# A new fixed-step schedule for a selective-scan layer on eight cores: more work inside the slots, an all-bank prologue, casting DMAs

**Profiler page.** One profiled execution on the slowest core, in us unless ns is written; L12 is line 12 of the kernel. 1 busy time (PEld: TensorE's weight loads), 2 busy tenths in 40 slices (PEclk: granted clock), 3 DMA queues, 4 the chain that ended last, 5 costly groups with the idle time before them and its releaser, 6 DMA issues.

```text
span 3723.8 us, 37381 instructions; the slowest of 8 cores (3676.3 to 3723.8 us)
## 1 busy us (share of the span) xinstructions
PE 2518.7 (68%) x9861; PEld 982.3 (26%) x10048; DVE 2689.7 (72%) x1473; ACT 2189.3 (59%) x2905; POOL 2398.7 (64%) x760
## 2 busy tenths in 40 slices
PE   5882666757764666767655677667656665559999
PEld 2331222222221222222211223222212221114444
DVE  4111888888886888788866887888889999981111
ACT  5551777777764777677745766766555555541111
POOL 9102777767776777667756777777788888862222
PEclk9996777877886877777877888888778886659999
DMA  6646222232236322332244311212441112115554
GB/s 185 177 134 141 85 83 75 78 88 85 68 78 100 92 86 76 102 99 85 81 90 87 88 46 50 53 49 56 46 83 34 37 39 72 23 49 153 159 158 130
DMA packets 185221, 325.93 MB, mean 88 GB/s; under 512 B 79535, under 2 KB 96303, under 8 KB 181816
## 3 DMA queue, kind: packets, MB, share of 16 engines
q1 hardware_dynamic: 185016, 323.53, 33.3%
HBM read 226.87 MB, written 96.61 MB: 87 GB/s over the span
## 4 chain that ended last, share of the span: by engine, by line
PE 37%; DVE 25%; issue 15%; ACT 10%; DMA 7%; POOL 3%; SPq 2%; another core or an unknown queue 1%; DVEq 1%; ACTq 0%; POOLq 0%
DVE hb L656 22%; PE psf L965 11%; PE psf L1009 6%; PE psf L1142 6%; PE psf L1020 4%; POOL pbf L1198 3%; PE psf L983 3%; PE psf L1128 3%; ACT psf L826 3%; DMA brep<-b_sp 2%; ACT lnf L712 2%; DMA cd_sp<-uc 1%; DMA xb<-x_tm 1%; DMA wst<-wz_t 1%; PE psf L1044 1%
## 5 line engine op out<-in xcount | busy, mean ns | idle before, releaser
L1198 POOL TENSOR_TENSOR pbf<-wu,brep 128x2048 bf16<-128x2048 bf16 x512 | 2085.7, 4076 | 774.3 <-DVE hb L656 699.9
L656 DVE TENSOR_TENSOR_SCAN hb<-psf,hst,pbf 128x1024 bf16<-128x1024 f32 x768 | 1751.6, 2332 | 245.8 <-ACT psf L826 183.7
L826 ACT ACTIVATE psf<-dl,aneg 128x1024 f32<-128x1024 f32 x1024 | 1135.9, 1114 | 677.7 <-DVE hb L656 669.3
L1020 PE MATMUL psf<-hb,idb 128*128 128x512 bf16 x1978 | 716.4, 465 | 1030.3 <-DVE hb L656 820.4
L656 DVE TENSOR_TENSOR_SCAN hb<-psf,pbf 128x1024 bf16<-128x1024 f32 x256 | 570.9, 2273 | 142.3 <-ACT psf L826 119.0
L965 PE MATMUL psf<-xh,win 128*128 128x512 bf16 x2048 | 570.7, 438 | 40.8 <-ACT lnf L712 26.1
L1020 PEld LDWEIGHTS psf<-hb,idb 128*128 128x128 bf16 x2048 | 171.4, 102 | 1467.6 <-issue 1377.3
L1009 PE MATMUL psf<-uc,wdt 128*128 128x512 bf16 x2025 | 523.9, 416 | 5.6 <-ACT bsb L769 4.1
L965 PEld LDWEIGHTS psf<-xh,win 128*128 128x128 bf16 x2048 | 224.4, 111 | 388.8 <-issue 231.9
L1009 PEld LDWEIGHTS psf<-uc,wdt 128*128 128x128 bf16 x2048 | 218.4, 107 | 308.3 <-issue 123.2
L678 DVE TENSOR_TENSOR uc<-psf,uc 128x512 f32<-128x512 f32 x64 | 44.3, 692 | 337.2 <-PE psf L1146 337.2
(11 more groups left out here) (74 smaller groups left out, 1861.9 us busy)
## 6 DMA issues: line engine op xcount, KB each, us to landing
win<-win_sp SPq DMA_DIRECT2D x48, 512.0 KB, 5.2
wdt<-wdt_sp SPq DMA_DIRECT2D x48, 512.0 KB, 6.0
wst<-wz_t SPq DMA_DIRECT2D x40, 512.0 KB, 5.9
sz_sp<-szo SPq DMA_DIRECT2D x128, 128.0 KB, 4.2
brep<-b_sp SPq DMA_DIRECT2D x16, 1024.0 KB, 36.2
szr<-sz_sp SPq DMA_DIRECT2D x64, 256.0 KB, 4.6
yb_sp<-yb SPq DMA_DIRECT2D x64, 256.0 KB, 3.7
brep<-yb_sp SPq DMA_DIRECT2D x32, 512.0 KB, 7.3
```

What stands on the lines that cost most here:

```text
L656: h.tensor_tensor_scan(hb[:, m % 8, :], dab[m % 2], pbf[:, m // 2 % 3, s % 2, :], 0.0 if c == 0 else hst[:, j, s:s + 1], ALU.mult, ALU.add ...
L826: h.activation(dab[m % 2], dl[:, q % 2, :], AF.Exp, scale=aneg[:, q % NJ, s:s + 1]).then_inc(a_da, 1)
L1020: x = h.matmul(yps[:, p * HT:(p + 1) * HT], idb[:], hb[:, m % 8, p * HT:(p + 1) * HT], start=(s == 0), stop=False)
L1198: h.tensor_tensor(pbf[:, m // 2 % 3], wu[:, q % 2, None, :].broadcast_to([128, 2, TS]), brep[:, 2 * k:2 * k + 2, :], ALU.mult).then_inc(g_ ...
```

**Old kernel.**

| | us |
|---|---|
| time, median of 2 runs (lowest to highest) | 3851.56 (3779.88 to 3923.25) |
| the profiled execution, its own time | 3725.51 |
| its span, slowest core | 3723.8 |
| spans of the eight cores | 3676.3 to 3723.8 |
| VectorE busy | 2689.7 (72%) |
| TensorE busy | 2518.7 (68%) |
| GpSimd busy | 2398.7 (64%) |
| ScalarE busy | 2189.3 (59%) |

**Task.**

```python
xn = _layernorm(x)                                   # outer norm
# recurrent branch on xn; it norms a second time
xn2 = _layernorm(xn) * ln_gamma + ln_beta
u, z = split(xn2 @ in_proj_w)                        # 2 x [4096, 2048]
u = silu(causal_depthwise_conv4(u, conv_w) + conv_b)
Bm = (u @ x_proj_w)[..., 16:]                        # [4096, 16]
delta = softplus(u @ dt_proj_w + dt_proj_b)          # [4096, 2048]
A = -exp(A_log)                                      # [2048, 16]
for t in range(4096):                                # per channel, 16 states
    h = h * exp(delta[t][:, None] * A) + (u[t] * delta[t])[:, None] * Bm[t][None, :]
    y[t] = h.sum(-1)
s = ((y + u * D_param) * silu(z)) @ out_proj_w + xn
# gate branch, on the outer norm
g = silu(tanh(xn @ weight @ aux_weight1 @ aux_weight2 + bias))
out = x + s * g
```

**Patch.**

- Prologue: u, the convolution and the transposes of the layer norm get PSUM banks of their own; z of chunk 0 is no longer made there; the B projection and the first half of delta 0 are added up as soon as each block of u is there; 24 instead of 16 tiles are normed (half of the remaining ones go through the slots of chunk 1, normed by ScalarE). The reciprocal root comes from a power on GpSimd instead of Ln and Exp on ScalarE. VectorE instead of ScalarE copies u out of PSUM.
- z of chunk 0 is made in the slots of chunk 0, a second copy of the input being kept in `lnx` for it. SiLU of z is taken in a step of its own, on bf16 data in SBUF.
- The weight products of the gate branch move from chunk 3 to the slots of chunk 2.
- 24 of the 32 output tiles (`OJ`) are made in slots 1 to 15 of chunk 3; 8 stay in the tail, with two instead of four buffers.
- The weights for delta, z of the prologue and the last stage are cast by DMAs that GpSimd issues (`narrow`) and go from DRAM to DRAM; casts on ScalarE are gone.
- Every job beside the steps has a fixed step for each engine (`STEP` with exceptions per chunk); a pair is one step for each half of the 1024 columns, and a step of 16 or more lies in the next slot. The y sum lags the scan by one step and starts in step 6 of a slot. `upre`, `cdg` and the z buffers have two or three copies instead of one.

The diff, cut to its core:

```diff
+LNN = (1, 3, 5, 7, 9, 11, 12, 13)
+LNT = (2, 4, 6, 8, 10, 12, 13, 14)
+NPRE = NT - len(LNT)
+LAG, Y0 = 1, 6
+STEP = {
+    "d": (2, 3), "rl": (4, 5), "ex": (5, 6), "ln": (6, 7), "dd": (7, 8),
+    "e": (8, 9), "eo": (9, 10), "T": (2,), "To": (3, 4), "Tn": (4,),
+    "u": (10, 11), "uo": (11, 12), "z": (12, 13), "zo": (13, 14),
+    "v": (14, 15), "vs": (17,), "es": (17,), "zs": (17,),
+    "m": (8, 9), "mo": (9, 10), "x": (7,), "xo": (9,), "g": (17,), "st": (3,), "rt": (9,), "sh": (8,), "no": (9, 10),
+}
+LAST = {
+    "u": (1, 1), "uo": (2, 2), "v": (3, 3), "vs": (5,), "x": (6,), "xo": (8,),
+    "d": (8, 8), "rl": (10, 11), "ex": (11, 12), "ln": (12, 13),
+    "dd": (13, 14), "e": (15, 16), "eo": (16, 17), "m": (15, 16), "mo": (16, 17),
+    "z": (17, 18), "zo": (18, 19), "zs": (33,),
+}
+MORE = [
+    {"g": (19,)},
+    {"dd": (7, 9), "g": (16,), "sh": (7,), "d": (2, 4), "vs": (16,),
+     "es": (16,), "zs": (16,), "T": (1,)},
+    {"ex": (6, 7), "v": (15, 15)},
+    {"g": (19,), "rl": (4, 6), "ln": (7, 8)}]
+MLAST = [
...
+OJ = {1: 2, 2: 2, 3: 1, 4: 2, 5: 1, 6: 2, 7: 2, 8: 1, 9: 2, 10: 1, 11: 2,
+      12: 2, 13: 1, 14: 2, 15: 1}
+OF, OS = (6, 13), (10, 17)
+OT, OV, OG = (11, 17), ((13, 14), (17, 19)), (21, 27)
+
...
+        xh0 = uc[:, 1, NK:NJ].rearrange("p a (k t) -> p a k t", k=NK)
+        xb = lnx[:, 0:4 * D].bitcast(F32).rearrange("p (n d) -> p n d", n=2)
+        ln_tm = lnx[:, 4 * D:6 * D].rearrange("p (n d) -> p n d", n=2)
+        lnf = lnx[:, 6 * D:8 * D].rearrange("p (n k t) -> p n k t", n=2, k=NK)
+        xs = [xb[:, 0, :], xb[:, 1, :], pbx[:, 0:D], pbx[:, D:2 * D]]
+        xhz = lnx.rearrange("p (a k t) -> p a k t", a=TT, k=NK)
         fbx = dl.rearrange("p a t -> p (a t)")
...
+            def load_xhz():
+                for p in range(2):
+                    filled(h, p, "T", NPRE - 1)
+                h.wait_ge(v_nm, NPRE)
+                h.dma_start(out=lnx[:], in_=xh0.rearrange(
+                    "p a k t -> p (a k t)")).then_inc(d_xhz, 16)
...
+            def norm(n, p):
+                h.wait_ge(v_nr, n - NPRE + 1)
+                filled(h, p, "T", n - 1)
+                i = h.activation(
+                    ln_tm[:, p, :], xb[:, n % 2, :], AF.Identity,
+                    bias=nm[:, n, 1 - p:2 - p], scale=rr[:, n, 1 - p:2 - p])
                 if p:
...
+            for i in range(NJ + 1):
+                if i < NJ:
+                    for p in range(2):
+                        in_proj("u", i, p)
+                if i:
+                    for p in range(2):
+                        conv(i - 1, p)
+                if i == 3:
+                    h.wait_ge(v_xp, 1)
+                    h.wait_ge(d_wdt[0], 16)
+                    for k in range(2):
+                        x_first(k)
+                        dt_first(k)
+                elif i > 3:
+                    x_first(i - 2)
+                    dt_first(i - 2)
+                if i:
+                    tile_t(TT + i - 1)
+            x_first(NJ - 1)
+            dt_first(NJ - 1)
+            dt_proj(0, 1)
             h.wait_ge(g_c, 1)
 
...
+                    for m in sums(q * S + s):
+                        y_sum(m)
+                    for r in due(q, s, "T"):
+                        tile_t(ln_tile(r))
+                    for r in due(q, s, "x"):
+                        for p in range(2):
+                            x_proj(c + 1, p)
+                    for p in range(2):
+                        for r in due(q, s, "e", p):
+                            in_proj("z", r, p)
+                    for p in range(2):
+                        for r in due(q, s, "m", p):
+                            ffn_w(r, p)
+                    for p in range(2):
+                        for r in due(q, s, "u", p):
+                            in_proj("u", r + NJ, p)
+                    for p in range(2):
+                        for r in due(q, s, "z", p):
+                            in_proj("z", r + NJ, p)
+                    for p in range(2):
+                        for r in due(q, s, "v", p):
+                            conv(r + NJ, p)
+                    for p in range(2):
+                        for r in due(q, s, "d", p):
+                            dt_proj(r + 1, p)
+                    for k in range(2):
+                        o = out_tile(slot_of(q, s, OS[k]), k)
+                        if o is not None:
                             for p in range(2):
+                                fill(p, "s", o)
+                                tile_s(o, p, main[p]).then_inc(p_b[p], 1)
+                        o = out_tile(slot_of(q, s, OF[k]), k)
+                        if o is not None:
                             for p in range(2):
+                                fill(p, "f", o)
+                                tile_f(o, p, main[p]).then_inc(p_b[p], 1)
...
+            def narrow(dst, src, done):
+                h.dma_start(out=dst, in_=src).then_inc(done, 16)
+
+            def narrow_dt(j):
+                narrow(wdt_sp[j], wdt_t[j], d_dc[j])
+
+            def narrow_z(j):
+                narrow(win_sp[j][:, W1:2 * W1], win_t[j][:, W1:2 * W1],
+                       d_zc[j])
+
+            def narrow_last(a):
+                narrow(wz_sp[2 * a:2 * a + 2].rearrange(
+                    "a (p b) d -> (a p) (b d)", b=2),
+                    wz_t[2 * a:2 * a + 2].rearrange(
+                        "a (p b) d -> (a p) (b d)", b=2),
+                    d_wzs if a < 12 else d_wos)
+
+            def roots(n):
+                h.wait_ge(v_ve, n + 1)
+                h.tensor_tensor(rr[:, n, :], ve[:, n, :],
+                                cells[:, C_RT:C_RT + 2], ALU.pow).then_inc(
+                                    g_rr, 1)
...
+                    if q < 11 and k == 1:
+                        narrow_dt(q + 5)
+                    if q + 3 < NJ and k == 3:
+                        narrow_z(q + 3)
+                    if 9 <= q < 29 and k == 3:
+                        narrow_last(q - 9)
+                    for r in range(2):
+                        o = out_tile(slot_of(q, 2 * k + 1, OG[r]), r)
+                        if o is not None:
+                            add_x(o)
```

More of the change, by code:

```diff
@@ L23 @@
 P_CB, P_DTB, P_GAM, P_BET, P_D = 0, 16, 32, 40, 48
[L24 to L42, removed]
-        return None
[L44 to L58, removed]
+C_ONE, C_CL, C_RT = 0, 1, 2
@@ new lines, in due, with sums, slot_of, ln_tile @@
+def due(q, s, key, p=0):
+    return [r for r in (q - 2, q - 1, q)
+            if has(r, key) and (q - r) * S + s == at(r, key)[p]]
+def sums(n):
+    return [m for m in range(max(0, n - S), n + 1)
+            if max(m + LAG, m // S * S + Y0) == n]
+def slot_of(q, s, step):
+    return q + (s - step) // S if (s - step) % S == 0 else -1
+def ln_tile(q):
+    return NPRE + LNT.index(q % NJ)
+def ln_next(q):
+    return NPRE + LNN.index(q % NJ)
+def part(q, p):
+    h, t = divmod(q % NJ, NJ // 2)
+    return h, t // 4, 2 * (t % 4) + p
@@ L59, in bank_order, with tiles_in, out_tile @@
+def tiles_in(q):
+    return OJ.get(q % NJ, 0) if q // NJ == NCH - 1 else 0
+def out_tile(q, k):
+    c, j = divmod(q, NJ)
+    if q < 0 or c < NCH - 1 or k >= OJ.get(j, 0):
+        return None
+    return sum(OJ[i] for i in OJ if i < j) + k
+NIN = sum(OJ.values())
+def bank_order(p):
+    if p:
+        yield "x", 0
     yield "d", 0
@@ L249, in lnf_of, with group @@
[L249 to L254, removed]
+        def group(p, kind, n):
+            if kind == "T" and n < NPRE:
+                return p_t[p], e_t[p], n
+            if kind == "u" and n < NJ:
+                return p_u[p], e_u[p], n
+            if kind == "v" and n < NJ:
+                return p_v[p], e_v[p], n
+            return p_b[p], e_b[p], GRP[p][kind, n]
@@ new lines, in place, with filled, read_out @@
+        def place(p, kind, n):
+            if kind == "T" and n < NPRE:
+                return bank[2 + p]
+            if kind == "u" and n < NJ:
+                return bank[4 + p]
+            if kind == "v" and n < NJ:
+                return bank[p]
+            return main[p]
+        def filled(h, p, kind, n):
+            s, _, k = group(p, kind, n)
+            h.wait_ge(s, k + 1)
+        def read_out(h, p, kind, n):
+            _, s, k = group(p, kind, n)
+            h.wait_ge(s, k + 1)
@@ L416, in _ @@
+                if q + 2 < NQ:
+                    load_wdt(q + 2)
+                for r in (q - 2, q - 1):
+                    if has(r, "zs") and r + at(r, "zs")[0] // S == q:
+                        store_sz(r + NJ)
+                if has(q - 1, "u") and q % NJ and q % NJ < NJ - 1:
+                    load_item(q + NJ + 1)
+                    load_cd(q + NJ + 1)
                 if q:
                     store_y(q - 1)
+                if c:
                     load_sz(q)
-                if pending(q) is not None:
-                    store_sz(pending(q))
@@ L456, in _ @@
-                if c < NCH - 2 and j in LNJ:
```

(136 more changed lines are left out.)

1273 lines of the change are left out of this document (644 added, 629 removed).

**Estimate beforehand.** VectorE was taken to set the pace in the slots, with the order of work beside the scans costing time. From 3724 us, minus 290 (tail), 110 (prologue) and 150 (slots), 550 in all, gave 3170; predicted 3180 us, range 3080 to 3390.

**Outcome.** Change in run time: -15.4%.

| | before | after |
|---|---|---|
| time, median (lowest to highest) | 3802.94 us (3714.68 to 3923.25, 10 runs) | 3160.02 us (3146.16 to 3279.55, 12 runs) |
| ratio after to before | | 0.846, 95% interval 0.8425 to 0.8495 |
| span of the profiled execution, slowest core | 3723.8 us | 3144.6 us |
| TensorE, VectorE, ScalarE, GpSimd busy | 68, 72, 59, 64% | 76, 84, 66, 78% |

A forecast was written before the change was run, and what follows sets the result against it.

The forecast's parts named there:

- The tail: Tail after the last scan: 32 tiles take 386 us, 12.1 each; moving 24 into slots saves 290 us.
- The last chunk: Slots of chunk 3: 1.5 tiles, some 78 matmuls a slot; TensorE needs about 38 us at clock 0.8; put at 45.
- the forecast's slow case: Slots with tiles: TensorE's clock falls to 0.5, about 130 matmuls, 56 us a slot, kernel 3900 us; slower given 0.03.
- The slots: All four chunks: 64 slots at about 43.5 us each give minus 150 us in sum.
- the term of the prologue: Before the scans: 256 z matmuls, 52 us, and most of a 111 us stretch with VectorE busy 43 go; about minus 110.
- The early slots: Slots before the last chunk, 48.4 us each: order of work beside the scans costs time; should come near 43 us.
- one item of four: Early slots: fixed steps, a lagging y sum, later casts and less ScalarE work together bring them near 43 us.
- The casting DMAs: Issued by GpSimd, without a price in the rows: not free, but nothing left for them beyond the 43.5 us a slot.

**Why the prediction was right, and where a term was off.**

The change makes the kernel 579 us shorter in the traces (3723.7 to 3144.6 us), where 550 were forecast, and 3160 us were measured for 3180. No single cause carries it. The largest single one is the move of 24 output tiles from the tail, where TensorE worked alone, into the slots of chunk 3: with these tiles alone put back the tail grew by 279 us and chunk 3 shrank by 97, so the move is worth 182 us. The same run parts the rest: 250 us came off the slots after the first (213 in chunks 0 to 2, and 37 in chunk 3, which without tiles took 613.7 us for 650.4 before and which the weight products had left too), 92 off the prologue and 56 off slot 0.

**The tail, forecast minus 290 us, measured minus 278.** Right. 32 tiles took 390 us with TensorE 96% busy, and the eight that stayed take 112 us, 14.0 each. Why a tile costs more there than the 12.2 us of the long tail was not tried.

**The last chunk, forecast 45 us a slot, measured 44.4.** The size was right and the reason was not. The forecast counted TensorE's new matmuls, 78 a slot, and its clock. By the tail's own rows a tile is 57 matmuls (1819 for 32), which makes 85 a slot, and 152 in all were recorded in a slot, not the 130 of the forecast's slow case, in which the clock falls to half and the kernel takes 3900 us. But VectorE waited for TensorE only 16 us in that chunk. With the tiles taken out again the same 16 slots took 613.7 us instead of 710.8; a tile costs 4.0 us in a slot. A third of it is VectorE's own two products (32 us in all), more than half is waiting for ScalarE, 53 us against 2 without tiles. ScalarE makes tanh and SiLU, with two table loads a tile, between two decays, and there are two buffers of decay: 51 of the 53 us stand in front of the first decay after them. TensorE's clock did not fall so: it was 0.73 in chunk 3 of before, TensorE busy 59%, 0.66 with the new schedule without tiles, TensorE busy 57%, and 0.91 with tiles, busy 79%. The Trainium skill, TensorE: Matmul & The Clock Gate, What's actually happening, says that the throttled state is the default and that activity releases it; the three windows agree.

**The slots, forecast minus 150 us in all, measured minus 153 without slot 0.** That the two agree is luck. The forecast set 64 new slots of 43.5 us, 2784 us, against 63 old ones, 2926 us, though it had counted slot 0 in the term of the prologue too. For 63 slots 43.5 us would have been minus 186, and they took 44.0 us each. The early slots came to 43.1, 46.7 and 41.5 us, where about 43 were forecast.

The forecast named the lag of the y sum as one item of four and gave it no price. It was the dearest single item to take out. With one constant changed, so that TensorE adds a step's result in that step and not one later, the kernel took 3575.5 us: 431 us of the 579 were gone, and the slots of chunks 1 and 2 were slower than before the change. VectorE's wait for ScalarE in chunk 2 rose from 42 to 208 us. With ScalarE's copies of z, u and the weight products then placed one step later as well, the kernel took 3263.7 us. So the lag is not worth 431 us by itself. ScalarE is at a step when the scan before it has ended; without the lag TensorE begins that step's products only after the scan of the step. A copy one step behind its product then stands in ScalarE's queue in front of the next decays and waits for it, while VectorE runs out of decays. The lag and the distance between product and copy have to fit each other, and the fixed steps fit them.

The forecast had no term for the layer norm, which left VectorE in the slots. It had cost VectorE 42 us in chunk 0 and 42 in chunk 1, in pairs of which the first half took 0.79 us and the second 4.55 us, standing behind a product of GpSimd; now nothing of it is in chunk 0, and in chunk 1 ScalarE does it in 19.6 us. VectorE's busy time fell by 54 us in chunk 0 without slot 0, which shrank by 66, and by 40 us in chunk 1, which shrank by 70. This is read from the rows, and no run puts the norm back alone. Chunk 2, which has no norm on either side, shrank by 78: there VectorE's wait for ScalarE fell by 39 us, for GpSimd by 23, and for TensorE before the gate by 26.

**ScalarE's tables and casts.** One change of table fewer a slot was worth 43 us in chunks 1 and 2: with the SiLU of z two or three steps away from that of the convolution the kernel took 3188.9 us. A switch cost 1.28 us of ScalarE, and half of the added time reached the end of chunk 2. The Trainium skill, ScalarE: Activation LUTs, What ACT_TABLE_LOAD costs, gives 1283 ns for the load, which the trace shows to the digit, and 2.66 us for a switch with a drain behind it. By that the 30 loads added in chunk 2 would be an estimated 80 us of ScalarE. No drain is seen here: a tanh began 0.02 us after its table load had ended. The forecast named later casts and less work on ScalarE, a cast being 1.05 us of it, and overlooked the 54, 28 and 28 us in which ScalarE stood before the first cast of a chunk for its data. With the two stops of 28 us taken out of the old kernel, all casts still made, it became 35 us shorter. The casting DMAs, for which the forecast left nothing extra, cost GpSimd 29 us in 52 issues.

**The prologue, forecast minus 110 us together with slot 0, measured minus 148.** This is the term that was mis-sized. The forecast took 52 us for the z matmuls and most of the 68 us in which VectorE idled between 300 and 411 us. It gave nothing to the separate banks. With the transposes, u and the convolution put back into one pair of banks the first scan started at 272.9 instead of 220.9 us: the banks alone are 52 us. The other 40 us of the prologue are left to z and to the rest of the new order, not split by a run. They are close to what TensorE's busy time lost, 223 us before and 185 with one pair of banks, while its idle time was the same in both, 89 and 88 us. So z itself, with 52 us, was if anything put too high.

Slot 0 shrank from 93.4 to 37.1 us. The trace of before has ScalarE stopped in it for 54.3 us at a cast, VectorE waiting 48.9 us for a decay, and GpSimd waiting 10.0 us for B; no run took that one stop away. In slots 16 and 32 of the old kernel, with such a stop of 28 us each taken out, 14 and 13 us were gained, since VectorE then waited longer for GpSimd, whose rows of B were not there. So a stop of that kind is not worth its full length.

**What stays open.** What slot 0's stop of 54.3 us was worth, what the z products alone cost in the prologue, and how much of the early slots' gain is the layer norm: these are argued from the rows and were not tried. Of the 431 us of the lag 119 did not come back with the later copies, and the rest of the copies was not placed anew.

**What to carry to other kernels.**

When one engine sets the pace and another is idle 40% of the time, a stage in which that other engine works alone is paid twice; moving 24 tiles beside the scans traded 11.6 us a tile for 4.0. In a loop where every engine has its own row of work and two buffers lie between them, place each job by the moment at which each engine comes to that step: an engine must not wait for a result that another will only begin after the event which both are waiting for. Look at an engine's longest single waits and not only at their sum, and ask what else stands behind such a wait in the same queue.

**What was not expected of the hardware.**

The same instruction of VectorE, one half of a layer norm, float32 128x1024 to bf16, took 0.82 us on average in the prologue of before and 2.67 us in the slots. Groups of VectorE, first 0 to 420 us, then 1125 to 1941 us of before:

```profile
L563 DVE TENSOR_SCALAR ln_tm<-xb,st,rr 128x1024 bf16<-128x1024 f32 x16 | 12.4, 817 | 167.1 <-ACT rr L697 167.1
```

```profile
L563 DVE TENSOR_SCALAR ln_tm<-xb,st,rr 128x1024 bf16<-128x1024 f32 x16 | 42.0, 2669 | 0.0
```

The 2.67 us are a mean of two kinds. The halves come in pairs, and in all 16 pairs in the slots the first took 0.79 us and the second 4.54 to 4.56 us. One pair, and the product of GpSimd beside it:

```profile
1405.49 5.25 DVE L563 TENSOR_SCALAR ln_tm<-xb,st,rr 128x1024 bf16<-128x1024 f32 x2
1405.72 4.47 POOL L1198 TENSOR_TENSOR pbf<-wu,brep 128x2048 bf16<-128x2048 bf16 x1 [0.42 <-DVE hb L656]
```

The first half began 0.23 us before the product and kept its speed, and the product took 4.47 instead of 4.06 us. The second began at 1406.19 us, while the product ran, and ended 0.55 us after it. The Trainium skill, SBUF — State Buffer, SBUF: two separate sides, describes a port pair that VectorE and GpSimd take as an exclusive lock for a whole instruction; these durations agree with it. The scans show nothing of the kind: those that read a carried state took 2.34 us wholly beside such a product and 2.33 us with GpSimd idle.

TensorE's granted clock in chunk 3 went up when more work was given to it, from 0.66 to 0.91. And casting DMAs issued by GpSimd cost it 0.5 to 0.6 us each, while the mean product beside them still took 4.06 us.
